# Node loops of a four-layer graph network on one core, divided into more stages that run one turn apart

**Profiler page.** One profiled execution on the slowest core, in us unless ns is written; L12 is line 12 of the kernel. 1 busy time (PEld: TensorE's weight loads), 2 busy tenths in 40 slices (PEclk: granted clock), 3 DMA queues, 4 the chain that ended last, 5 costly groups with the idle time before them and its releaser, 6 DMA issues. The chain is left out here.

```text
span 13118.0 us, 269122 instructions
## 1 busy us (share of the span) xinstructions
PE 8795.3 (67%) x35997; PEld 5896.3 (45%) x35997; DVE 6416.4 (49%) x21972; ACT 1268.1 (10%) x2364; POOL 9453.6 (72%) x9975
## 2 busy tenths in 40 slices
PE   6888888777777767777765555556666666555555
PEld 5666666555555545555542222224444444222222
DVE  4444444455555566666664444444444444444444
ACT  1000001333333300000010000001000001000000
POOL 5777775677777577777747777775777775777776
PEclk6555556555555555555555555555555556555555
DMA  4333332444444211111111111112222221111111
GB/s 100 86 86 86 85 86 68 99 105 105 106 105 105 59 39 40 40 39 40 39 31 29 29 29 29 29 29 60 56 56 56 56 56 42 29 29 29 29 29 35
DMA packets 951762, 750.17 MB, mean 57 GB/s; under 512 B 651072, under 2 KB 666530, under 8 KB 950323
## 3 DMA queue, kind: packets, MB, share of 16 engines
q0 software_dynamic: 314400, 375.36, 13.2%
q1 hardware_dynamic: 616668, 361.62, 10.3%
q10 hardware_dynamic: 19512, 3.36, 0.1%
HBM read 649.93 MB, written 84.39 MB: 56 GB/s over the span
## 5 line engine op out<-in xcount | busy, mean ns | idle before, releaser
L1275 PE MATMUL PS<-arena 128*64 128x128 f32 (+2 forms) x23278 | 6141.7, 434 | 3786.3 <-DVE agg L305 1881.1
L1275 PEld LDWEIGHTS PS<-arena 128*64 128x64 f32 (+2 forms) x23278 | 3668.2, 224 | 6037.4 <-issue 3071.6
L254 POOL DMA_INDIRECT arena<-table,idxw x4992 | 4738.6, 949 | 1637.7 <-issue 1434.7
L233 POOL DMA_INDIRECT arena<-table,idxw x4833 | 4560.0, 944 | 1534.7 <-issue 1322.9
L305 DVE TENSOR_TENSOR agg<-PS,agg 64x128 f32 (+2 forms) x9825 | 2807.4, 286 | 4965.1 <-PE PS L1275 4523.4
L296 DVE TENSOR_SCALAR arena<-PS,rel 128x128 f32<-128x128 f32 x6505 | 2195.8, 338 | 9.6 <-issue 9.5
L1275 PE MATMUL PS<-W,arena 17*128 17x64 f32 (+5 forms) x5092 | 1004.7, 386 | 54.4 <-ACT arena L712 30.1
L1275 PEld LDWEIGHTS PS<-W,arena 17*128 17x128 f32 (+3 forms) x5092 | 948.3, 292 | 153.7 <-issue 113.8
L1194 DVE TENSOR_TENSOR_SCAN arena<-arena,PS 64x512 f32<-64x512 bf16 x416 | 529.1, 1272 | 585.0 <-PE PS L1449 581.5
L1275 PE MATMUL PS<-big 128*128 128x64 f32 x3328 | 769.2, 413 | 16.3 <-DMA big<-dst_term 13.5
L1275 PEld LDWEIGHTS PS<-big 128*128 128x128 f32 x3328 | 742.1, 328 | 66.1 <-issue 57.3
(11 more groups left out here) (110 smaller groups left out, 2210.9 us busy)
## 6 DMA issues: line engine op xcount, KB each, us to landing
arena<-table,idxw POOLq DMA_INDIRECT x9825
arena<-table ACTq DMA_DIRECT2D x6400, 0.2 KB
arena<-table SPq DMA_DIRECT2D x6400, 0.2 KB
arena<-ea_in SPq DMA_DIRECT2D x208, 256.0 KB, 3.0
edge_term<-arena SPq DMA_DIRECT2D x208, 256.0 KB
big<-relative SPq DMA_DIRECT2D x208, 256.0 KB
big<-dst_term SPq DMA_DIRECT2D x1664, 32.0 KB
arena<-edge_term SPq DMA_DIRECT2D x208, 256.0 KB
```

The source lines that it names most:

```text
L233: pool.indirect_dma_start(out=ps.msg[:, j, :], out_offset=None, in_=table[ps.k], in_offset=bass.IndirectOffsetOnAxis(ap=idxw[:, j:j + 1], ...
L254: pool.indirect_dma_start(out=ps.msg[:, j, :], out_offset=None, in_=table[ps.k], in_offset=bass.IndirectOffsetOnAxis(ap=idxw[:, j:j + 1], ...
L1275: return pe.matmul(out_, lhsT, rhs, start=start, stop=stop)
```

**Timings so far.**

| | before |
|---|---|
| time, median of 3 runs | 13152.76 us (13126.61 to 13154.01) |
| the profiled execution | 13119.81 us, span 13118.0 us |
| busy share | PE 67%, DVE 49%, ACT 10%, POOL 72% |
| granted TensorE clock, mean | 0.521 of full speed |
| one indirect transfer on POOL | 949 ns (L254, layers 0 to 2), 944 ns (L233, layer 3) |
| one one-hot tile on DVE (L296) | 338 ns with the row of numbers read from PSUM, 304 and 298 ns with it read from SBUF |

**Reference program.**

```python
h = jnp.maximum(_layernorm(x, axis=-1), 0.0)
x = x + _L0_gnn_ref(h, edge_attr_64, src, dst, ...)   # sum over edges, then relu(h @ W1 + b1) @ W2 + b2
h = jnp.maximum(_layernorm(x, axis=-1), 0.0)
x = x + _L1_gnn_ref(h, edge_index, edge_attr_16, ...) # relu of target, source and edge terms, summed; update; layer norm
h = jnp.maximum(_layernorm(x, axis=-1), 0.0)
x = x + _L2_gnn_ref(h, src, dst, ...)                 # maximum over edges of h_theta[src] + (h_phi - h_theta)[dst]
h = jnp.maximum(_layernorm(x, axis=-1), 0.0)
x = x + _L3_gnn_ref(h, src, dst, ...)                 # three SAGE layers: relu(h @ w_self + mean(h[src]) @ w_neigh + b)
return x
```

**Change tried.**

- Layer 0's node loop, two stages before, has four: aggregate product and ReLU (B0), output product and addition (B1), norm (BY), transposes and table products (BT). The norm stands ahead of the node sum in VectorE's turn. GpSimd adds the bias and writes the normed rows for the transposes in another order of chunks, so that transposes take pairs of chunks and the table products use the two halves of the array in turn.
- Layer 1's loop gets a fifth stage (CU), which copies the table and subtracts one turn later. GpSimd makes the bias term for the next nodes before it scales, shifts and adds.
- Layer 2's loop has four stages: copy of the aggregate (D0), transposes and addition (D1), norm (DY), transposes and self product (DT). Clearing and the last addition go from VectorE to GpSimd.
- In the two loops between the SAGE passes the self product stands before the transposes on TensorE, and the copy of the transposes before the ReLU on ScalarE.
- The first indices of each pass after the first are loaded before the node loop instead of behind it, and the one-hot tiles of layer 1 take their row of numbers from PSUM.

The core of the diff; layers 1 and 2 on TensorE and ScalarE follow the same pattern:

```diff
--- before.py
+++ after.py
...
-                dve.tensor_scalar(out=S[:, j % U, :], in0=w("iota") if ps in (PL1, PL2) else iota_ps, scalar1=column[:, bass.ds(i * U + j, 1)],
+                dve.tensor_scalar(out=S[:, j % U, :], in0=w("iota") if ps is PL2 else iota_ps, scalar1=column[:, bass.ds(i * U + j, 1)],
                                   scalar2=None, op0=ALU.is_equal).then_inc(ps.s_ready, 1)
...
-        BX = Stage("bx", pe="Z O", act="zT", dve="bias x", pool="zero")
-        BY = Stage("by", pe="HT TAB", act="squared std hT tab", dve=NORM.format(""), pool="h", sp="stored")
-        C0 = Stage("c0", pe="H1T RU", act="hc hc2 agT h1T h1T2 rT rT2", pool="zero hb", on=dict(pe=AY, act=AX0))
+        B0 = Stage("b0", pe="Z", act="zT", pool="zero xb", on=dict(pe=AY, act=AX0))
+        B1 = Stage("b1", pe="O", dve="x", on=dict(dve=AX0))
+        BY = Stage("by", act="squared std", dve=NORM.format(""), pool="even odd", on=dict(act=AX1, dve=AX1))
+        BT = Stage("bt", pe="HT TAB", act="hT hT2 tab", sp="stored", on=dict(act=AY))
+        C0 = Stage("c0", pe="H1T RU", act="hc hc2 agT h1T h1T2 rT rT2", pool="zero hb", on=dict(pe=B0, act=B0, pool=B0))
         C1 = Stage("c1", pe="O", act="vsquared vstd", dve="v0 v " + NORM.format("v"), pool="scaled shifted x",
-                   on=dict(act=AX1, dve=AX0))
-        CY = Stage("cy", act="squared std", dve="sum centred sumsq var rstd normed2 normed", on=dict(act=AY, dve=AX1))
-        CT = Stage("ct", pe="HT THPH", act="hT hT2 tab", dve="diff", sp="stored")
-        DX = Stage("dx", pe="T", act="aggc", dve="zero y keep kept x", pool="zero")
-        DY = Stage("dy", pe="HT SELF", act="squared std hT", dve=NORM.format(""), sp="stored")
-        DZ = Stage("dz", act="self")
-        E0 = Stage("e0", act="aggc", pool="zero", on=dict(act=C0, pool=C0))
-        E1 = Stage("e1", pe="M", dve="mean sum", on=dict(pe=C0, dve=C1))
-        E2 = Stage("e2", pe="ZT", act="z", sp="stored", on=dict(pe=C1, act=C1))
-        E3 = Stage("e3", pe="SELF", act="zT", dve="self", on=dict(pe=CT, act=CT, dve=CT))
+                   on=dict(pe=B1, act=BY, dve=B1, pool=BY))
+        CY = Stage("cy", act="squared std", dve="sum centred sumsq var rstd normed2 normed", on=dict(act=BT, dve=BY))
+        CT = Stage("ct", pe="HT THPH", act="hT hT2", on=dict(pe=BT))
+        CU = Stage("cu", act="tab", dve="diff", sp="stored")
+        D0 = Stage("d0", act="aggc", pool="zero", on=dict(act=C0, pool=C0))
+        D1 = Stage("d1", pe="T", dve="y keep kept", pool="clear x", on=dict(pe=C0, dve=C1, pool=C1))
+        DY = Stage("dy", act="squared std", dve=NORM.format(""), sp="stored", on=dict(act=C1, dve=CY))
+        DT = Stage("dt", pe="HT SELF", act="hT self", on=dict(pe=C1, act=CY))
+        E0 = Stage("e0", act="aggc", pool="zero", on=dict(act=D0, pool=D0))
+        E1 = Stage("e1", pe="M", dve="mean sum", on=dict(pe=D1, dve=D1))
+        E2 = Stage("e2", pe="ZT", act="z", sp="stored", on=dict(pe=DT, act=DY))
+        E3 = Stage("e3", pe="SELF", act="zT", dve="self", on=dict(pe=CT, act=CT, dve=CU))
...
+            def first_idx(ps):
+
+                idx_in(sp, ps, 0, 0)
+                idx_in(sp, ps, 0, 1)
+
+            first_idx(PL1)
...
-
-            idx_in(sp, PL1, 0, 0)
-            idx_in(sp, PL1, 0, 1)
...
+            first_idx(PL2)
+            store_loop(CU, "act.tab", c_tb_f, table_nm[2], NF)
...
+            def loop_b(k, x, v, y, t):
+                m = k - 2
+                if x:
+                    B0.after(pool, k, "pe.Z")
+                    on_pool(B0, k, "zero", pool.tensor_copy(agg[:, ncol(k)], w("zero").to_broadcast([P, NC])))
+                    on_pool(B0, k, "xb", pool.tensor_tensor(n3(x_nm[:, nf(k)]), n3(x_nm[:, nf(k)]), spread_row("b2"), ALU.add))
+                if y:
+                    hm = n3(h_nm[:, nf(m)])
+                    BY.after(pool, m, "dve.normed")
+                    if t:
+                        BT.after(pool, k - 3, "pe.HT")
+                    on_pool(BY, m, "even", pool.tensor_copy(hs[:, 0::2, :], hm[:, 0:NA // P, :]))
+                    on_pool(BY, m, "odd", pool.tensor_copy(hs[:, 1::2, :], hm[:, NA // P:C7, :]))
+
+            skewed(pool, "pool", (B0, B1, BY, BT), loop_b)
...
+            def loop_c(k, x, v, y, t, u):
                 n = k - 1
                 if x:
                     C0.after(pool, k, "act.agT")
                     C0.done(pool.tensor_copy(agg[0:D, ncol(k)], w("zero")[0:D].to_broadcast([D, NC])), "pool", "zero")
+                if x:
+                    if v:
+                        C1.after(pool, n, "dve.v")
+                    C0.after(pool, k, "pool.zero")
+                    C0.done(pool.tensor_tensor(c_hb, n3(h_nm[:, nf(k)]), spread_row("bu2"), ALU.add), "pool", "hb")
                 if v:
+                    C0.after(pool, k if x else n, "pool.hb")
                     C1.after(pool, n, "dve.vnormed")
                     on_pool(C1, n, "scaled", pool.tensor_tensor(c_vn, c_vn, spread_row("gamma"), ALU.mult))
                     on_pool(C1, n, "shifted", pool.tensor_tensor(c_vn, c_vn, spread_row("beta"), ALU.add))
                     on_pool(C1, n, "x", pool.tensor_tensor(x_nm[:, nf(n)], c_vn_f, x_nm[:, nf(n)], ALU.add))
-                if x:
-                    if v:
-                        C1.after(pool, n, "dve.v")
-                    C0.done(pool.tensor_tensor(c_hb, n3(h_nm[:, nf(k)]), spread_row("bu2"), ALU.add), "pool", "hb")
-
-            skewed(pool, "pool", (C0, C1, CY, CT), loop_c)
+
+            skewed(pool, "pool", (C0, C1, CY, CT, CU), loop_c)
             pool_gathers(pool, PL2, PL2.used, 1)
             barrier(pool, "pool")
-            zero_loop(DX, "act.aggc")
+            
+            def loop_d(k, x, v, y, t):
+                if v:
+                    on_pool(D1, k - 1, "clear", pool.tensor_copy(kept, w("zero").to_broadcast([P, NF])))
+                if x:
+                    D0.after(pool, k, "act.aggc")
+                    on_pool(D0, k, "zero", pool.tensor_copy(agg[0:D, ncol(k)], w("zero")[0:D].to_broadcast([D, NC])))
+                if v:
+                    D1.after(pool, k - 1, "dve.kept")
+                    on_pool(D1, k - 1, "x", pool.tensor_tensor(x_nm[:, nf(k - 1)], kept, x_nm[:, nf(k - 1)], ALU.add))
+
...
+            def loop_b(k, x, v, y, t):
+                n, m, r = k - 1, k - 2, k - 3
+                if t:
+                    split_copy(BT, r, "hT", hT, 5, "pe.HT", "pe.TAB<")
                 if y:
                     copy(BY, m, "squared", sq_f, xc_f, "dve.centred", func=ACT.Square)
+                if x:
+                    if v:
+                        B1.after(act, n, "pe.O")
+                    copy(B0, k, "zT", zT, bank(2, NC), "pe.Z", func=ACT.Relu, bias=w("b1"))
+                if y:
                     copy(BY, m, "std", stat[:, 3], stat[:, 2], "dve.var", func=ACT.Sqrt)
-                if x:
-                    copy(BX, k, "zT", zT, bank(2, NC), "pe.Z", "pe.O<", func=ACT.Relu, bias=w("b1"))
-                if y:
-                    copy(BY, m, "hT", hT[0:D], bank(5, NC, rows=D), "pe.HT", "pe.TAB<")
-                    copy(BY, m, "tab", tb2.rearrange("p h c f -> p c h f"),
+                if t:
+                    copy(BT, r, "tab", tb2.rearrange("p h c f -> p c h f"),
                          bank(0, NC).rearrange("p (c h f) -> p c h f", c=C7, h=2), "pe.TAB", "sp.stored<")
 
-            skewed(act, "act", (BX, BY), loop_b)
+            skewed(act, "act", (B0, B1, BY, BT), loop_b)
 
 
...
+                if u:
+                    CT.after(act, k - 4, "pe.THPH")
+                    copy(CU, k - 4, "tab", c_tb, n3(bank(0, NC))[:, :, 0:D], "sp.stored<", "dve.diff<")
...
-                if t:
-                    copy(CT, r, "tab", c_tb, n3(bank(0, NC))[:, :, 0:D], "pe.THPH", "sp.stored<", "dve.diff<")
...
-                m = k - 1
+            def loop_b(k, x, v, y, t):
+                n, m = k - 1, k - 2
                 if y:
                     norm_centre(BY, m, n3(x_nm[:, nf(m)]))
                     norm_var(BY, m)
-                    BY.after(dve, m, "pe.HT<", "pool.h<")
-                    norm_scale(BY, m, hs)
-                if x:
-                    xk = x_nm[:, nf(k)]
-                    chain(BX, k, "bias", dve.tensor_tensor(n3(xk), n3(xk), bcast("b2"), ALU.add))
-                    BX.after(dve, k, "pe.O")
-                    chain(BX, k, "x", dve.tensor_tensor(xk, bank(4, NF), xk, ALU.add))
-
-            skewed(dve, "dve", (BX, BY), loop_b)
+                    norm_scale(BY, m, n3(h_nm[:, nf(m)]))
+                if v:
+                    xn = x_nm[:, nf(n)]
+                    B0.after(dve, n, "pool.xb")
+                    B1.after(dve, n, "pe.O")
+                    chain(B1, n, "x", dve.tensor_tensor(xn, bank(4, NF), xn, ALU.add))
+
+            skewed(dve, "dve", (B0, B1, BY, BT), loop_b)
 
...
+            setup(dve.tensor_copy(iota_ps, w("iota")))
...
+                if u:
```

(165 more changed lines are left out.)

75 lines of the change are left out of this document (28 added, 47 removed).

**Outcome.** The edit hardly moved the run time (-0.31%).

The changed kernel takes 13107.16 us (median of 7 runs, 13103.56 to 13110.03) where the kernel before takes 13151.55 us (7 runs, 13126.61 to 13155.2); the medians differ by 44 us. The ratio is 0.9969 with a 95% interval of 0.9957 to 0.998, so the gain is some 41 us (26 to 57), or 0.3%.

A forecast was written before the change was run, and what follows sets the result against it. GpSimd's issue of indirect transfers was taken to bound the gather passes, so only the gaps between them would shrink; the terms summed to minus 55 to 60 us, giving 13093 us (13045 to 13125).

The forecast's parts named there:

- The passes are set by GpSimd's issue: Six gather passes: almost the whole time, GpSimd issuing 949 ns transfers; one-hot tiles from PSUM cost VectorE 34 ns more, hidden.
- Layer 1, minus 20: Layer 1's node loop: bias term ahead cuts the 11.70 us turn to 9.2, saving 25 us; additional stage gives 5 back.
- Layer 2, minus 15: Layer 2's node loop, 8.38 us a turn: four stages leave VectorE some 6.3 us; saves 23 us, filling and draining cost 8.
- Layer 0, minus 5: Layer 0's node loop: TensorE work shortens, a chain of 7.5 us (full clock) or 10 (half) remains; filling takes most gain.
- slow case: Layer 0's pipeline at half clock, GpSimd's new work slowing three loops 2 us a turn: about 13185 us; slower overall 0.04.
- Early indices, minus 10: First gather's wait after each node loop: indices loaded during the loop save an estimated 2 us at each of five passes.
- The exchanged transposes on TensorE in the SAGE loops, minus 5: The two SAGE node loops: the exchanged transposes were estimated to save about 5 us.

**Why the prediction was right in its sum and wrong in its parts.**

The medians differ by 44 us of 13152 (ratio 0.9969, 0.9957 to 0.998), and the gain comes from the node loops between the gather passes: these gaps are 41 us shorter in sum (679.85 to 639.25 us), while GpSimd issues its 9825 indirect transfers no faster (944 to 949 ns each before, 946 to 952 after). Three small moves make nearly all of it. Put alone into the old kernel (indices loaded ahead of the loops, GpSimd's bias term ahead of its scaling in layer 1, ScalarE's copies ahead of its ReLU in the two SAGE loops) they shorten the gaps by 37 us, to 642.9, and the kernel took 0.9976 of the old time (0.9966 to 0.9985), 31 us less where the whole change gave 44 on the same chip. The new four-stage loops of layers 0 and 2, the largest part of the diff, give 3 us together by the first two profiles, and 1 us by those of one chip.

The forecast was 55 to 60 us less, 13093 us. Its parts:

- *The passes are set by GpSimd's issue, and a slower one-hot tile from PSUM hides behind it.* This held as far as the runs go: transfers took 943 to 952 ns in every run. Whether the PSUM source helps or costs in layer 1 stays open, since two profiles of the same old kernel differ by 11.7 us in that pass (2085.5 and 2097.2 us).
- *Layer 1, minus 20: with the bias term ahead, VectorE's own work sets a turn of 9.2 us.* The mechanism was right, the term too large. The loop gained 14.2 us and its turn fell from 11.70 to 10.80 us. With the bias term put back behind the scaling, VectorE's wait of 2.45 us was back and the gap was 197.92 us (178.04 as changed); without the new fifth stage, which copies the table and subtracts a turn later, it was 176.41 and 179.07 in two runs. So the bias term's place is the cause; what the additional stage costs, 5 us in the forecast, can't be told from the scatter. What was mis-sized is VectorE's turn, which has 8.8 us of work (73.41 us in a window of 90 us) and 2.0 us of short gaps. Some of the work got longer, since more of GpSimd's work now falls beside it: the pair that scales has 1.7 us of it beside it instead of 1.2 and takes 1.98 us instead of 1.42, and the centring, which had none, takes 1.04 instead of 0.62. The Trainium skill, SBUF — State Buffer, section "Who interferes with whom", says that a VectorE instruction with two SBUF inputs contends with a GpSimd instruction that reads SBUF, and one with at most one SBUF input (outside certain fast modes) does not. The trace agrees: both slowed operations read two SBUF tiles while GpSimd reads one or two; the difference of table halves, which reads PSUM and one SBUF tile, took 0.62 us beside GpSimd's bias term, as long as it took before.
- *Layer 2, minus 15: some 6.3 us of VectorE's work remain in a turn.* This step failed. The turn is 8.1 us for 8.38, the loop gained 2.9 us. VectorE has 5.5 us of work in a turn (47.28 us in a window of 70), even less than forecast, but its work is not what sets the turn: TensorE transposes the norm ahead of the aggregate (1.68 and 1.01 us), VectorE waits for the second, and its norm is what the next turn's first transposes wait for, so one chain still runs through everything. With the two sets of transposes exchanged the turn was 7.75 us and the gap 129.58 instead of 135.09 us. Besides, VectorE's scaling on this chain takes 1.26 us beside the addition that went to GpSimd, where it took 0.62. Busy time divided by turns was taken for a turn's length, without following the chain in the new order.
- *Layer 0, minus 5: a chain of about 7.5 us at the full and 10 at the half clock remains.* Right in the length, though no row stood behind it: the turn is 9.7 to 10.6 us, and the loop gained 0.3 us. But the old turn was already 9.6 us in the mean, so four stages shortened nothing, and the clock fell from 0.72 to 0.60, as the forecast had feared for its slow case. The chain's weak link was not seen. ScalarE's square root stands behind a ReLU that waits 4.76 us for TensorE. With the root put ahead of that ReLU most turns took 6.2 to 6.3 us, and the gap was 120.92 instead of 158.88 us, at a granted clock of 0.83 for 0.60: nearly as much as the whole change gave.
- *Early indices, minus 10, estimated at 2 us a pass without a row for it.* 8.2 us measured, 1.2 to 2.4 a pass: the first transfer starts 1.0 to 1.5 us behind the barrier, where it was 2.5 to 3.9 us.
- *The exchanged transposes on TensorE in the SAGE loops, minus 5.* The two loops gained 14.9 us, and TensorE's order is not the main reason: with it alone the gaps were 84.46 and 98.14 us, as before when the early indices are counted off (84.1 and 98.1); with ScalarE's order alone they were 81.80 and 88.37 us, with both 80.54 and 86.70. The prediction passed over the two lines that moved on ScalarE. In the second loop the ReLU, the two copies behind it, and VectorE's addition, mean and sum were one chain of 5.74 us; with the copies ahead it is 4.9 to 5.0 us.

So the sum came out near by luck in part, because of two errors that point in opposite ways: layers 0, 1 and 2 and the indices gave 24 us less than their terms, the SAGE loops 10 us more.

**What to carry to other kernels.**

In a loop where each engine runs its own stream, write down the one chain that leads from a step back to the same step a turn later; only what leaves this chain shortens the turn, and moving a single line on a side engine can do more than new stages. A step that is short and on the chain (a square root of 0.2 us) must not stand behind a long one that waits for another engine. Busy time divided by turns is only the bound below which the turn can't fall.

**What the runs showed of the hardware.**

- Indirect transfers issued by GpSimd run at slightly different paces with the same code: 1.2483, 1.2496 and 1.2509 us each in the SAGE passes. Old and new programs took 1.2483 to 1.2484 on one chip, and on another the changed kernel and the old one with three parts took 1.2496 both. What sets the pace was not tested. Over 9825 transfers 2.6 ns are some 25 us, more than half of the change's gain, so that one profile of each kernel shows 15 us of the 44; the gaps, which repeat within 2.5 us in two profiles of one kernel, and times from one chip show the rest.
- In layer 0's loop the mean granted clock, between the levels of 1.2 and 2.4 GHz, was 0.60 with TensorE waiting on the long chain (turn 9.7 to 10.6 us, TensorE busy 111.45 us), and 0.83 with the chain shortened (most turns 6.2 to 6.3 us, busy 80.05 us). The higher clock came with the shorter wait; its own share of the 38 us was not measured.
